# Audio tower on one core: the embedding of a group moved one round earlier, and the first expert tiles woven into the last rounds

## The chip, the cores and the metric

The kernel runs on 1 core of one Trainium2 chip. The core has five engines that each work through an instruction list of their own, in order: TensorE (PE, matmuls; PEld is its weight load), VectorE (DVE), ScalarE (ACT), GpSimd (POOL) and SyncE (SP, which here only starts DMAs). They meet through semaphores. The metric is device time in microseconds (us) from the first to the last instruction with what lies around it. The granted clock is the share of full speed at which TensorE ran; its two levels are 1.2 and 2.4 GHz.

## What is computed

The input is 128 audio sequences of 1000 x 16. The reference, cut to what matters:

```python
patches = x[:, idx, :].reshape(B, 124, 256)              # window 16, stride 8
y = patches @ W.T + b                                    # the embedding
h = layernorm(y) * gamma + beta
n = layernorm(h)                                         # without gamma, beta
q, k, v = n @ Wq.T + bq, n @ Wk.T + bk, n @ Wv.T + bv
h = h + softmax(q @ k.T / scale) @ v                     # 124 tokens a sequence
f = layernorm(h)
w = softmax(relu(f @ rw1 + rb1) @ rw2 + rb2)             # router over 6 experts
top_w, top_i = top_k(w, 2)
out = h + sum over the 2 chosen experts of softmax(top_w) * expert(f)
# expert: relu(f W1 + b1) -> relu(. W2 + b2) -> . W3 + b3, all 256 x 256, fp32
```

There are 128 x 124 = 15872 tokens, each routed to two experts.

## The kernel before

**Part A, the rounds.** The sequences are taken in G = 32 groups of four. A software pipeline runs over rounds; in round `it` stage s works on group it - s. In the kernel before there are five stages, 0 to 4, and 36 rounds, 0 to 35. The constant DRAIN is 33. Each engine's `step(it, group_of)` writes out the order of its work in a round by hand: `x0` is the group in stage 0 (or None), `x1` that in stage 1, and so on. What a group goes through:

- stage 0: ScalarE rounds the input to `xT_hi` (L840), VectorE makes the rest `xT_lo` (L1042), TensorE embeds into banks 6 and 7 (L566 with `tok_proj`), VectorE takes statistics from these banks (L1003, L1006), GpSimd raises them to the power -1/2 (`rstd`, L492 and L495), VectorE makes `y` (L1084) and `h` (L1091), statistics of `h`, `rstd` again, `nmr` (L1136), ScalarE makes the normed rows `xn1` (L918).
- stage 1: TensorE transposes `xn1` (L606), ScalarE evicts `xn1T` and its high half (L858, L862), VectorE makes the low half `xn1T_lo` (L1062), TensorE makes the query (L566 with `q_proj`, banks 0 and 1) and, at the end of the round, the value (banks 6 and 7, shared with the embedding); ScalarE evicts both (`qT` L896, `v_sb` L925).
- stage 2: scores (L615, bank 5), `negmax` (L1056), the exponentials `probs` (L878), their transposes (L688, bank 4) and eviction `pT` (L901), times the value (L710, banks 1 and 2), added to `h` (L1144), statistics, `rstd`; SP stores `h` to `out`.
- stage 3: ScalarE makes the rows to route, `rec` (L869); TensorE transposes them (L653, banks 3 and 4), ScalarE evicts `xn2T` (L885); hidden layer of the router (L696, bank 5), eviction `rhT` (L905), logits (L718); VectorE makes `lshift` (L1199).
- stage 4: ScalarE takes `pexp` (L849), VectorE the probabilities (L1206 and on) and the two chosen experts (`top_two`, L1221 and on), TensorE counts ranks (L674 to L680, bank 3), VectorE makes row numbers, and GpSimd scatters the group's rows into per-expert regions of DRAM, eight indirect DMAs a group (L503), part of them in the next round.

Rounds 0 to 27 also split the expert weights into high and low halves, three chunks a round up to round 3 and one a round after: ScalarE makes `half_w` (L910), VectorE the low part (L1131), SP stores it. In round 23 VectorE also chooses the expert whose first six tiles are computed early (`choose_early`). In round 0 `fold()` multiplies the query and key weights into one.

**Part B, the expert tiles.** 67 tiles of 512 routed rows follow. A tile t: SP loads its rows (`xg`), `turn(t)` transposes them (L747), `read_rows` and `rows_low` split them (L937 to L940, L1301), `first_layer(t)`, `second_layer(t)` (L758), `third_layer(t)` (L785), `rows_out` and `gate_rows`, and GpSimd adds the result into `out` by four indirect DMAs (L552), after all its scatters. In the kernel before, tile 0's `turn` and first two layers and tile 1's `turn` and first layer stand in rounds 33 to 35; then

```python
turn(2, 0); third_layer(0); second_layer(1)
for t in range(2, NT):
    first_layer(t, 2); turn(t + 1, 0); third_layer(t - 1); second_layer(t)
```

Tiles 0 to 5 belong to the expert chosen early. For the rows and weights from tile 6 on, SP needs a table that VectorE makes from the final counts (`tile_table_rows`, `tile_table_experts`, L1257 to L1298); SP writes it to DRAM (L428), reads it back (L430), waits for all scatters, and then loads the rows of tile 6 (L379).

## Time and profile before

| | us |
|---|---|
| median of 3 runs (1305.42 to 1306.99) | 1306.05 |
| the profiled execution | 1304.3 |
| its span, first to last instruction | 1302.5 |
| mean granted clock in it | 0.981 |
| busy PE / PEld / DVE | 1226.8 / 1076.0 / 1059.6 |
| busy ACT / POOL | 837.1 / 926.7 |

Part A ends at about 680 us, part B fills the rest. The durations below come from the one profiled execution. Matmuls are pipelined: a matmul's row covers its flight, and the next one starts before it ends, so the cost of a block of matmuls is read from its start to the start of the next block. The same holds for rows of VectorE and ScalarE to a smaller degree.

### The profile page before, as it was taken

The page shows a single profiled execution, that of the slowest core. Times are in us where ns is not written, and L with a number is a line of the kernel's source. Part 1 is how long each engine was busy: PE and PEld are TensorE (multiplying, and loading weights), DVE is VectorE, ACT ScalarE, POOL GpSimd, SP SyncE. Part 2 cuts the span into 40 slices and gives each one's busy share as a digit, 9 for nine tenths or more (in the row PEclk, how much of TensorE's full clock was granted, in tenths as well). Part 3 has the DMA queues.
Part 4 walks back from the last instruction along what each step waited for, and adds up shares of the span by engine and source line. Part 5 has one row for each costly group of instructions (what it writes and reads, how often), then busy time and mean ns, then how long its engine had stood idle before and what let it go on. Part 6 is the DMA issues. An engine that isn't in the chain of part 4 may idle for free.

```text
span 1302.5 us, 28239 instructions
## 1 busy us (share of the span) xinstructions
PE 1226.8 (94%) x7888; PEld 1076.0 (83%) x7888; DVE 1059.6 (81%) x3593; ACT 837.1 (64%) x1838; POOL 926.7 (71%) x740
## 2 busy tenths in 40 slices
PE   3899999999999989999879999999999999999994
PEld 3788888888888878888668898888888888888893
DVE  4689889989999989989688787878787877777783
ACT  1577667667667757756656666666767676666662
POOL 2127787788788777788878678677676767776776
PEclk8899999999999999999999999999999999999997
DMA  2234555544444434456568989776696787687755
GB/s 78 85 121 115 137 148 153 140 110 124 118 114 116 120 106 113 111 142 185 141 164 207 261 200 215 140 128 112 125 228 114 124 186 160 111 176 166 132 56 60
DMA packets 137192, 180.45 MB, mean 139 GB/s; under 512 B 38344, under 2 KB 103500, under 8 KB 137036
## 3 DMA queue, kind: packets, MB, share of 16 engines
q0 software_dynamic: 75456, 69.19, 32.7%
q1 hardware_dynamic: 60316, 108.67, 27.2%
q8 instruction: 64, 1.05, 0.3%
q10 hardware_dynamic: 1264, 0.79, 0.2%
q14 instruction: 92, 0.75, 0.2%
HBM read 159.01 MB, written 101.49 MB: 200 GB/s over the span
## 4 chain that ended last, share of the span: by engine, by line
PE 48%; DVE 1%; POOL 1%; ACT 1%; issue 1%; POOLq 0%; DMA 0%; DVEq 0%; ACTq 0%
PE bank L758 28%; PE bank L785 15%; PE bank L747 4%; POOL out L552 1%; PE bank L566 0%; PE bank L696 0%; ACT rec L869 0%; DVE h L1144 0%; PE bank L710 0%; DVE x_lo L1301 0%; DVE stats L1003 0%; POOLq L90 0%; DMA out<-yo,tail 0%; DVE h L1091 0%; ACT xn2T L885 0%
## 5 line engine op out<-in xcount | busy, mean ns | idle before, releaser
L552 POOL DMA_INDIRECT out<-yo,tail x268 | 434.5, 1621 | 168.1 <-issue 135.2
L503 POOL DMA_INDIRECT expert_rows<-rec,row_i x256 | 350.1, 1368 | 72.7 <-issue 65.5
L954 ACT ACTIVATE h2v<-bank,small 128x512 f32<-128x512 f32 x134 | 92.3, 690 | 206.9 <-PE bank L758 188.8
L785 PE MATMUL bank<-w_sb,h_hi 128*128 128x256 f32 x1072 | 208.7, 288 | 2.0 <-issue 2.0
L758 PE MATMUL bank<-x_hi,w_sb 128*128 128x512 f32 x536 | 177.6, 392 | 4.4 <-DVE x_lo L1301 4.4
L758 PE MATMUL bank<-h_hi,w_sb 128*128 128x512 f32 x536 | 177.1, 391 | 1.8 <-issue 1.8
L785 PEld LDWEIGHTS bank<-w_sb,h_hi 128*128 128x128 f32 x1072 | 171.3, 191 | 2.4 <-issue 2.4
L785 PE MATMUL bank<-w_sb,h_lo 128*128 128x256 f32 x536 | 151.4, 283 | 0.0
L918 ACT ACTIVATE xn<-h,nmr,rstd 124x256 f32<-124x256 f32 x128 | 66.4, 590 | 124.4 <-DVE nmr L1136 120.5
L758 PEld LDWEIGHTS bank<-x_hi,w_sb 128*128 128x128 f32 x536 | 101.3, 189 | 26.0 <-issue 4.8
L495 POOL TENSOR_TENSOR rstd<-vareps,neghalf 124x4 f32<-124x4 f32 x96 | 115.0, 1198 | 8.0
L758 PEld LDWEIGHTS bank<-h_hi,w_sb 128*128 128x128 f32 x536 | 100.9, 188 | 21.8 <-issue 2.1
L960 ACT ACTIVATE yo<-yo,gcol 128x256 f32<-128x256 f32 x268 | 113.9, 498 | 2.7 <-DVE yo L1332 2.7
L1316 DVE CAST h_hi<-h1v 128x512 fp32r<-128x512 f32 x134 | 61.6, 460 | 63.8 <-ACT h1v L947 60.7
L566 PE MATMUL bank<-tok_proj,xT_hi 128*124 128x256 f32 x512 | 101.6, 291 | 10.6 <-DVE xT_lo L1042 9.4
L492 POOL TENSOR_SCALAR vareps<-mv 124x4 f32<-124x4 f32 x96 | 22.7, 237 | 121.9 <-DVE mv L1006 63.7
L758 PE MATMUL bank<-h_lo,w_sb 128*128 128x512 f32 x268 | 105.0, 392 | 0.0
L758 PE MATMUL bank<-x_lo,w_sb 128*128 128x512 f32 x268 | 104.8, 391 | 0.0
L785 PEld LDWEIGHTS bank<-w_sb,h_lo 128*128 128x128 f32 x536 | 102.7, 192 | 0.0
L1301 DVE TENSOR_TENSOR h_lo<-h2v,h_hi 128x512 fp32r<-128x512 f32 x134 | 93.0, 694 | 4.6
L1301 DVE TENSOR_TENSOR h_lo<-h1v,h_hi 128x512 fp32r<-128x512 f32 x134 | 93.0, 694 | 4.6
L1316 DVE CAST h_hi<-h2v 128x512 fp32r<-128x512 f32 x134 | 58.3, 435 | 46.0 <-ACT h2v L954 40.5
(190 smaller groups left out, 3141.0 us busy)
## 6 DMA issues: line engine op xcount, KB each, us to landing
w_sb<-split_weights SPq DMA_DIRECT2D x189, 512.0 KB
xg<-expert_rows SPq DMA_DIRECT2D x67, 530.0 KB
out<-h SPq DMA_DIRECT2D x32, 496.0 KB
split_weights<-half_w SPq DMA_DIRECT2D x36, 256.0 KB
small<-in_esmall SPq DMA_DIRECT2D x67, 134.0 KB
x_in<-in_x SPq DMA_DIRECT2D x32, 250.0 KB
expert_rows<-pad_rows SPq DMA_DIRECT2D x9, 530.0 KB
raw_w<-in_eweights SPq DMA_DIRECT2D x36, 128.0 KB
```

The lines of the kernel that those rows point to most:

```text
L495: pool.tensor_tensor(rstd[0:TOK, which, :], vareps[0:TOK, which, :], neghalf[0:TOK, :], ALU.pow).then_inc(ready, 1)
L503: pool.indirect_dma_start(rows_dram, bass.IndirectOffsetOnAxis(ap=row_i[0:TOK, slot, j, k:k + 1], axis=0), rec[0:TOK, slot, j, :], None).t ...
L552: pool.indirect_dma_start(out, bass.IndirectOffsetOnAxis(ap=tail[:, t % TAILS, j, E8:].bitcast(I32), axis=0), yo[:, t % YO, j, :], None, c ...
L566: mm = pe.matmul(bank, lhs[a], rhs[b], start=(first and n == 0), stop=(last and n == 2))
L747: mm = pe.transpose(banks[at + c][:, j * P:(j + 1) * P], xg[:, t % SLOTS, j, c * P:(c + 1) * P], ident[:])
L758: mm = pe.matmul(banks[bank + m][:], w[:, n, c, wh, m * P:(m + 1) * P], act[:, c, :], start=(c == 0 and p == 0), stop=(c == DC - 1 and p = ...
L785: mm = pe.matmul(banks[6 + b][:, (j % 2) * D:(j % 2 + 1) * D], act[:, c, j * P:(j + 1) * P], w[:, 2, c, wh, :], start=(c == 0 and p == 0), ...
L918: act.activation(xn1[0:TOK, j, :], h[0:TOK, g % KEPT, j, :], ACT.Identity, bias=nmr[0:TOK, 0, j:j + 1], scale=rstd[0:TOK, 1, j:j + 1]).the ...
L954: act.activation(h2v[:, m, :], banks[4 + m][:], ACT.Relu, bias=small[:, t % SLOTS, DC + m:DC + m + 1]).then_inc(S["h2_v"], 1)
L960: act.activation(yo[:, t % YO, j, :], yo[:, t % YO, j, :], ACT.Identity, scale=gcol[:, t % YO, j:j + 1]).then_inc(S["y_gated"], 1)
L1301: v.tensor_tensor(lo, val, hi.bitcast(F32), ALU.subtract).then_inc(ready, 1)
L1316: v.tensor_copy(hi[:, m, :], val[:, m, :]).then_inc(s, 1)
```

## The change

**The embedding goes one round ahead.** The pipeline runs from round -2. A stage -2 (`xs`) holds `xT_hi` and `xT_lo`; a stage -1 (`xa`) holds the embedding, its statistics, its `rstd` and `y`; stage 0 keeps `h`, the second statistics, `nmr` and `xn1`. So in round it TensorE embeds group it + 1. The input is loaded three rounds ahead.

**Orders.** On TensorE the transposes of the rows to route stand behind the query instead of in front of it, directly before the ranks and the transposes of the probabilities. On ScalarE the exponentials stand in front of `rec`, the eviction `pT` in front of `qT`, and `xT_hi` behind `gexp`. On VectorE `xT_lo` stands behind `rinv`, the embedding's statistics behind `nmr`, and `y` behind the statistics of stage 2. On GpSimd the scatters are split 5, 2 and 1 around the three `rstd`. The value goes to banks 4 and 3 instead of 6 and 7.

**Tiles.** `turn(0)` is in round 31, tile 0's layers in rounds 32, 33 and 34, tile 1's `turn` and first two layers in rounds 33 to 35, `turn(2)` in round 34. The rows of tiles 0 and 1 are loaded in rounds 26 and 27, those of 2 and 3 in rounds 30 and 31. The loop begins at `first_layer(2)` with `turn(3)`, and the two parts of the table are made at t = 2 and t = 3 instead of 1 and 2.

**Constants.** Some of GpSimd's constants are made later, and the other engines wait for fewer of them. `tail` is allocated ahead of the tiles.

```diff
-            for it in range(G + DEPTH - 1):
+            for it in range(-2, G + DEPTH - 1):
...
 # SyncE
-                if it + 1 < G:
-                    load_x(it + 1, (slot_it + 1) % RING)
+                if 2 <= it + 3 < G:
+                    load_x(it + 3)
...
+                if DRAIN - 7 <= it < DRAIN - 5:
+                    early_rows(it - (DRAIN - 7))
...
                 if DRAIN - 3 <= it < DRAIN - 1:
-                    t = 2 * (it - (DRAIN - 3))
-                    early_rows(t)
-                    early_rows(t + 1)
+                    early_rows(it - (DRAIN - 3) + 2)
...
 # GpSimd
-                if x0:
-                    g, slot, rnd = x0
-                    wait_apart(pool, S["ln1"], g * LN1_N + 2 * GB, S["pool_passed"])
-                    inverse_std(0, S["rstd1"], g)
-                if x5:
-                    scatter(x5[0], range(4, 6))
...
                     inverse_std(1, S["rstd2"], g)
                 if x5:
-                    scatter(x5[0], range(6, 8))
+                    scatter(x5[0], range(5, 7))
+                if xa:
+                    g, slot, rnd = xa
+                    wait_apart(pool, S["ln1"], g * LN1_N + 2 * GB, S["pool_passed"])
+                    inverse_std(0, S["rstd1"], g)
+                if x5:
+                    scatter(x5[0], range(7, 8))
...
-                    scatter(g, range(4 if g < G - 1 else GB * TOPK))
+                    scatter(g, range(5 if g < G - 1 else GB * TOPK))
...
 # TensorE, in step
+                if it == DRAIN - 2:
+                    pe.wait_ge(S["ln1"], (G - 1) * LN1_N + 3 * GB)
+                    turn(0, 6)
+                if it == DRAIN - 1:
+                    first_layer(0, 6)
                 if it == DRAIN:
-                    pe.wait_ge(S["v_ready"], G * 2)
-                    turn(0, 6)
-                if x0:
+                    second_layer(0, 6, S["h1_v"], 1)
+                if it == DRAIN + 1:
+                    first_layer(1, 6)
+                if it == DRAIN + 2:
+                    second_layer(1, 4, S["rh_sb"], G - 1)
+                if xa:
...
-                if it == DRAIN + 1:
-                    first_layer(0, 6)
-                if it == DRAIN + 2:
-                    first_layer(1, 6)
-                if x3:
-                    g, slot, rnd = x3
-                    for c in range(DC):
...
 # (the query)
...
+                if x3:
+                    g, slot, rnd = x3
+                    for c in range(DC):
+                        if c == 0:
+                            bank_read(pe, (S["v_ready"], it - 2, (it - 2) * 2 + 2), (S["pos"], it - 5, (it - 5) * POS_N + 1))
+                        else:
+                            bank_read(pe, (S["v_ready"], it - 2, (it - 2) * 2 + 1), (S["pT_sb"], it - 3, it - 2))
...
+                if it == DRAIN:
+                    pe.wait_ge(S["h2_v"], 2)
+                    turn(1, 6)
                 if it == DRAIN + 1:
                     pe.wait_ge(S["av"], G * AV_N)
-                    turn(1, 1)
+                    turn(2, 1)
+                    third_layer(0)
                     pe.wait_ge(S["xn2T_sb"], G * 2)
-                    pe.wait_ge(S["rh_sb"], G)
-                    second_layer(0)
...
-                            into = banks[6 + pair][0:TOK, j * D:(j + 1) * D]
+                            into = banks[4 - pair][0:TOK, j * D:(j + 1) * D]
...
 # TensorE, after the rounds
-            turn(2, 0)
-            third_layer(0)
-            second_layer(1)
-            pe.wait_ge(S["pos"], (G - 1) * POS_N + 1)
             for t in range(2, NT):
-                first_layer(t, 2)
-                if t + 1 < NT:
+                first_layer(t, 0 if t == 2 else 2)
+                if t == 2:
+                    pe.wait_ge(S["pos"], (G - 1) * POS_N + 1)
+                    turn(3, 2)
+                elif t + 1 < NT:
+                    if t == 3:
+                        pe.wait_ge(S["h1_v"], 6)
                     turn(t + 1, 0)
                 third_layer(t - 1)
-                second_layer(t)
+                second_layer(t, 4, S["h2_v"], t * 2 - 1)
...
 # VectorE, in step: moved behind rinv, nmr and the statistics of stage 2
+                if xs:
+                    g, slot, rnd = xs
+                    v.wait_ge(S["xT_high"], g + 1)
+                    v.tensor_tensor(xT_lo[:], x_in[:, slot, :], xT_hi[:].bitcast(F32), ALU.subtract
+                                    ).then_inc(S["xT_low"], 1)
                 for n in chunks_of(it):
...
+                if it == DRAIN - 2:
+                    rows_low(0)
+                if xa:
+                    g, slot, rnd = xa
+                    statistics(0, lambda j: embedded(j), S["ln1"], g * LN1_N, g)
...
+                if it == DRAIN - 1:
+                    split(0, h1v, h1_hi, h1_lo, S["h1_v"], S["h1_split"])
+                if xa:
...
+                        v.scalar_tensor_tensor(out=y[R, j, :], in0=embedded(j), scalar=mv[R, 0, j, 0:1],
+                                               in1=gamma_bc[R, :], op0=ALU.subtract, op1=ALU.mult).then_inc(S["ln1"], 1)
...
 # VectorE, after the rounds
-            for t in range(1, NT):
+            rows_out(0)
+            split(1, h2v, h2_hi, h2_lo, S["h2_v"], S["h2_split"])
+            for t in range(2, NT):
...
-                if t == 1:
+                if t == 2:
                     tile_table_rows()
-                if t == 2:
+                if t == 3:
                     tile_table_experts()
```

## Rows read from the trace of the kernel before

**Rows 1.** Busy by stage, rounds 31 to 35: window, length, engines, clock, DMA

```profile
601.70:680.40 78.70, 67.43 (x418) 54.88 (x417) 59.45 (x279) 45.29 (x108) 62.69 (x53) 0.96 0.56 152
```

**Rows 2.** Timeline of TensorE, round 16: start, length, operation, idle before and its releaser

```profile
318.65 1.09 PE L653 MATMUL bank<-ident,rec 124*128 124x124 f32 x8
319.50 0.48 PE L566 MATMUL bank<-xn1T_hi,q_proj 128*128 128x496 f32 x1
...
322.28 0.18 PE L674 MATMUL bank<-picked,before 124*124 124x32 bf16 x1
...
322.71 0.68 PE L688 MATMUL bank<-ident,probs 124*125 124x124 f32 x4
323.22 1.83 PE L696 MATMUL bank<-xn2T,rw_sb 128*128 128x496 f32 x4
```

**Rows 3.** Timeline of VectorE in the same round

```profile
314.48 0.67 DVE L1042 TENSOR_TENSOR xT_lo<-x_in,xT_hi 128x500 fp32r<-128x500 f32 x1
...
316.77 1.25 DVE L1062 TENSOR_TENSOR xn1T_lo<-xn1T,xn1T_hi 128x496 fp32r<-128x496 f32 x2
...
319.81 1.41 DVE L1003 BATCH_NORM_STATS2 stats<-bank 124x6 f32<-124x256 f32 x4
...
324.22 1.67 DVE L1091 SCALAR_TENSOR_TENSOR h<-y,rstd,beta_bc 124x256 f32<-124x256 f32 x4 [1.13 <-POOL rstd L495]
...
329.45 0.41 DVE L1131 TENSOR_TENSOR half_w<-raw_w,half_w 128x256 fp32r<-128x256 f32 x1
...
333.58 0.67 DVE L1042 TENSOR_TENSOR xT_lo<-x_in,xT_hi 128x500 fp32r<-128x500 f32 x1
```

**Rows 4.** Timeline of ScalarE in the same round

```profile
325.09 0.67 ACT L905 ACTIVATE rhT<-bank,rb_col 128x496 f32<-128x496 f32 x1 [1.09 <-PE bank L696]
325.66 0.41 ACT L910 ACTIVATE half_w<-raw_w 128x256 fp32r<-128x256 f32 x1
```

**Rows 5.** Timeline of VectorE, round 32, which has no group in stage 0

```profile
622.67 0.19 DVE L1206 TENSOR_REDUCE psums<-pexp 124x4 f32<-124x32 f32 x1 [0.29 <-ACT pexp L849]
```

**Rows 6.** Timeline of TensorE, ranks of rounds 33 and 34, right behind L653

```profile
644.35 0.20 PE L674 MATMUL bank<-picked,before 124*124 124x32 bf16 x1 [1.18 <-ACT xn2T L885]
...
661.02 0.20 PE L674 MATMUL bank<-picked,before 124*124 124x32 bf16 x1 [0.50 <-ACT xn2T L885]
```

**Rows 7.** Timeline of GpSimd, two of the three powers of round 16

```profile
314.24 0.23 POOL L492 TENSOR_SCALAR vareps<-mv 124x4 f32<-124x4 f32 x1 [0.87 <-issue]
...
327.73 0.23 POOL L492 TENSOR_SCALAR vareps<-mv 124x4 f32<-124x4 f32 x1 [0.43 <-issue]
```

**Rows 8.** Timeline of TensorE, transposes of `xn1` opening rounds 1, 2, 3 and 6

```profile
33.31 2.77 PE L606 MATMUL bank<-ident,xn 124*128 124x124 f32 x8 [8.55 <-ACT xn L918]
...
49.00 2.68 PE L606 MATMUL bank<-ident,xn 124*128 124x124 f32 x8 [3.01 <-ACT xn L918]
...
67.01 0.66 PE L606 MATMUL bank<-ident,xn 124*128 124x124 f32 x2
...
120.41 0.67 PE L606 MATMUL bank<-ident,xn 124*128 124x124 f32 x2 [0.18 <-DVE h L1144]
```

**Rows 9.** Timeline of TensorE, transposes of `xn1` opening rounds 28 and 31

```profile
544.25 0.67 PE L606 MATMUL bank<-ident,xn 124*128 124x124 f32 x2 [0.32 <-DVE h L1144]
...
601.70 1.01 PE L606 MATMUL bank<-ident,xn 124*128 124x124 f32 x8
```

**Rows 10.** Timeline of TensorE, the first layer of tile 0 in round 34

```profile
655.10 0.47 PE L758 MATMUL bank<-x_hi,w_sb 128*128 128x512 f32 x1 [3.77 <-DVE x_lo L1301]
```

**Rows 11.** Timeline of SyncE: the table out, the rows of tiles 6 to 8

```profile
694.53 0.86 SPq L428 DMA_DIRECT2D tile_table<-t_coli  x1
...
705.08 2.92 SPq L379 DMA_DIRECT2D xg<-expert_rows  x3
```

**Rows 12.** Timeline of TensorE, the transposes of tiles 5 and 6

```profile
702.63 1.03 PE L747 MATMUL bank<-ident,xg 128*128 128x128 f32 x8
...
711.84 1.03 PE L747 MATMUL bank<-ident,xg 128*128 128x128 f32 x8
```

More of the change, by code:

```diff
@@ L598, in step @@
             def step(it, group_of):
-                x0, x1, x2, x3, x4 = (group_of(s) for s in range(DEPTH))
+                xa, x1, x2, x3, x4 = (group_of(s) for s in (-1, 1, 2, 3, 4))
+                if it == 1:
+                    pe.wait_ge(S["bv_ready"], 1)
                 if x1:
@@ L667, in step @@
                         mm.then_inc(S["q_ps"], 1)
+                if x3:
[5 more added lines that the diff above has]
+                            bank_read(pe, (S["v_ready"], it - 2, (it - 2) * 2 + 1), (S["pT_sb"], it - 3, it - 2))
+                        for j in range(GB):
+                            pe.wait_ge(S["xn2_ready"], g * GB + j + 1)
+                            mm = pe.transpose(banks[3 + c][:, j * TOK:(j + 1) * TOK],
+                                              rec[0:TOK, g % SENT, j, c * P:(c + 1) * P], ident[0:TOK, 0:TOK])
+                        mm.then_inc(S["xn2T_ps"], 1)
                 if x4:
@@ L766, in first_layer, with second_layer @@
                 layer(t, 0, bank, x_hi, x_lo, S["h1_v"], t * 2 - 1, S["h1_ps"])
-            def second_layer(t):
+            def second_layer(t, bank, read, count):
                 pe.wait_ge(w_loaded[t % WSLOTS][1], fetched(t))
                 pe.wait_ge(S["h1_split"], t * 4 + 4)
-                layer(t, 1, 4, h1_hi, h1_lo, S["h2_v"], t * 2 - 1, S["h2_ps"])
+                layer(t, 1, bank, h1_hi, h1_lo, read, count, S["h2_ps"])
             def third_layer(t):
@@ L862, in step @@
                         act.activation(xn1T_hi[:, c, :], xn1T[:, g % 2, c, :], ACT.Identity).then_inc(S["xn1T_sb"], 1)
+                if x2:
+                    g, slot, rnd = x2
+                    act.wait_ge(S["score_max"], g + 1)
+                    for j in range(GB):
+                        act.activation(probs[0:TOK, j, 0:TOK], banks[5][0:TOK, j * TOK:(j + 1) * TOK], ACT.Exp,
+                                       bias=negmax[0:TOK, j:j + 1], accum_out=probs[0:TOK, j, TOK:TOK + 1]
+                                       ).then_inc(S["probs_ready"], 1)
                 if x3:
@@ L953, in second_values @@
                     wait(act, S["h2_split"], t * 4 - 2 + 2 * m)
-                    act.activation(h2v[:, m, :], banks[4 + m][:], ACT.Relu,
+                    act.activation(h2v[:, m, :], banks[bank + m][:], ACT.Relu,
                                    bias=small[:, t % SLOTS, DC + m:DC + m + 1]).then_inc(S["h2_v"], 1)
@@ L1037, in step @@
             def step(it, group_of):
-                x0, x1, x2, x3, x4 = (group_of(s) for s in range(DEPTH))
-                if x0:
-                    g, slot, rnd = x0
-                    v.wait_ge(S["xT_high"], g + 1)
-                    v.tensor_tensor(xT_lo[:], x_in[:, slot, :], xT_hi[:].bitcast(F32), ALU.subtract
-                                    ).then_inc(S["xT_low"], 1)
+                xs, xa, x0, x1, x2, x3, x4 = (group_of(s) for s in range(-2, DEPTH))
                 if x4:
                     probabilities(*x4)
-                if it == DRAIN + 2:
-                    rows_low(1)
                 if x3:
@@ L1153, in step @@
                 if it == DRAIN:
-                    rows_low(0)
+                    rows_low(1)
             def choose_early(g, slot, rnd):
@@ L1337, in _ @@
             pipeline(step)
-            for t in range(1, NT):
+            rows_out(0)
+            split(1, h2v, h2_hi, h2_lo, S["h2_v"], S["h2_split"])
+            for t in range(2, NT):
                 split(t, h1v, h1_hi, h1_lo, S["h1_v"], S["h1_split"])
```

175 lines of the change are left out of this document (89 added, 86 removed).

## The prediction

> **What bounds the kernel now.** I read the page first, then busy time by stage, then one round of part A engine by engine in the timeline, then the same for the first rounds, the last rounds and the first tiles. Part B is TensorE's: its matmuls follow one another without a gap, a tile every 9.21 us [rows 12], and nothing in the diff changes a tile's work. Part A is the place.
>
> In the steady rounds (6 to 27) the timeline repeats every 19.10 us: VectorE's `xT_lo` of rounds 16 and 17 stand that far apart [rows 3]. In this round VectorE sits idle once, 1.13 us before `h`, for GpSimd's `rstd` [rows 3]. So its list takes 19.10 - 1.13 = 17.97 us, and it is the bound. TensorE waits at each round's opening for VectorE's `h` of stage 2 and for `xn1` [rows 8, 9]; where it ran almost unhindered, in rounds 3 to 5, a round took (120.41 - 67.01) / 3 = 17.8 us [rows 8]. GpSimd waits 0.87 and 0.43 us a round [rows 7], which leaves 17.8 us of work. Three engines lie within 0.2 us of each other, so the 1.13 us can be had only if nothing else is added to any of the three.
>
> The rounds 31 to 35 and what follows to the end of tile 1's second layer take 78.70 us, of which TensorE is busy 67.43 [rows 1]: 11.3 us are idle there.
>
> **The steady rounds.** The new order gives `rstd` of the embedding most of a round, so the 1.13 us go. Two things come.
>
> First, `xT_lo` stood between `lshift` and the probabilities and covered ScalarE's `pexp`. Now the probabilities follow directly. Round 32 had no `xT_lo` either, and there VectorE waited 0.29 us for `pexp` [rows 5]; with the 0.08 us by which consecutive rows otherwise overlap I take 0.37.
>
> Second, a loop through three engines closes: `xn1T_lo`, query, transposes of the rows to route, ranks, transposes of the probabilities, router layer, `rhT`, weight chunk on ScalarE, chunk on VectorE. In the kernel before, TensorE made the transposes in front of the query, whose 2.78 us (319.50 to 322.28) hid their eviction. Now ranks (bank 3) and probabilities (bank 4) stand right behind them in the banks that ScalarE still has to empty. Where that order occurred, in rounds 33 and 34, the ranks waited 1.18 and 0.50 us [rows 6]; the first time ScalarE was held up by the exponentials, which now come early, so I take 0.50 for the ranks and 0.07 more for the second bank. From the end of `xn1T_lo`: 0.10 handover, query 2.78, transposes 0.85 (318.65 to 319.50), wait 0.57, ranks 0.43, transposes 0.51, router layer 1.83 [rows 2], handover 0.04, `rhT` 0.57 until the chunk, chunk 0.41 [rows 4], handover 0.05: 8.14 us until VectorE may start its chunk. The handovers are estimates from the gap between the router layer's end and `rhT` (325.05 to 325.09). VectorE itself arrives earlier: from the end of `xn1T_lo` (318.02) to the chunk (329.45) it needs 11.43 us; the embedding's statistics, `y` and the wait (319.81 to 324.22, 4.41 us) leave that stretch, and `xT_lo` (0.59) enters it [rows 3], so 7.61. It waits 0.53 for its chunk, and behind that wait stand `nmr`, the statistics, `h` of stage 2, `y` and the logits, that is the next round.
>
> A round is 17.97 + 0.37 + 0.53 = 18.87 us, 0.23 less than now; over the 22 steady rounds, -5.1 us. Bounds: with no second wait 18.34, -16.7 us; with the ranks waiting 1.18 (0.68 more), 19.55, +9.9 us.
>
> A rule speaks against this step: the Trainium skill, page "Perfetto Trace Analysis", section "Optimizing Tensor Performance", has independent groups of matmuls rotate through different PSUM banks so that emptying one overlaps the next. The new order puts three groups into two banks; the trace agrees, with the two waits of [rows 6].
>
> Rounds 28 to 30 have no chunk. TensorE sets them: 17.8, plus the 0.57, plus up to 0.37 because the value product needs bank 1, whose query is now evicted behind `pT`. I take 18.55, three rounds 55.65 against 601.70 - 544.25 = 57.45 [rows 9]: -1.8 us.
>
> GpSimd's `rstd` of stage 1 must lie behind two scatters less than before; its list still takes 17.8 us and fits a round of 18.87, so its new split costs nothing. The DMA starts that move (input three rounds ahead, rows of tiles 0 and 1 four rounds earlier) stand in SP's list behind work that is done by then; covered, they cost nothing. One late input before round 30 goes with them; it is inside the 57.45.
>
> **The first rounds.** Today TensorE waits 8.55 us before round 1 and 3.01 before round 2, and after these waits eight transposes take 2.77 and 2.68 us instead of 0.85 [rows 2, 8]: the lower clock level. Afterwards a second embedding, at the lower level some 5 us (an estimate: twice the query's 2.78), stands in front of `fold()`, and it waits for `y` of group 0. So `fold()` and the query weights are about 9 us later, and the 8.55 us shrink to little: round 1 opens 1.8 us later, my estimate. Round 2 then loses the 3.01 us and the slow transposes (1.8): round 3 opens about 3 us earlier, with 63.6 to 64 for 67.01. But its successors no longer run free: rounds 3 to 5 take 3 x 18.8 = 56.4 for 53.4 [rows 8], +3.0. At round 6 the sum is 0, between -4 and +3.
>
> **The last rounds.** Tile work fills the 11.3 us of idle time, and the embedding of group 31 is done before (about 3.4 us, an estimate from the query's 2.78 for somewhat less work). Against it: in round 31 the query has only `turn(0)` in front of it and waits some 2.9 us for `xn1T_lo`; and tile 1's first layer in round 34 waits for `rows_low(1)` as tile 0's does now, 3.77 us [rows 10]. So 78.7 - 3.4 - 11.3 + 2.9 + 3.8 gives about 71 us to the end of tile 1's second layer, 8 earlier.
>
> This gain meets the table. Today it leaves VectorE at 694.5, 14.1 us behind that second layer (680.40); SP asks for the rows of tile 6 10.55 us later [rows 11], and their transposes run at 711.84, 31.4 behind it [rows 1, 12]. With the table made one tile later in the loop it comes 14.1 + 9.21 = 23.3 us behind. Counted from round 31's opening: table at 71 + 23.3 = 94.3 (now 92.8), rows asked at 104.9 (now 103.4), landed by 110.4 to 111.6 if the load takes 5.5 to 6.76, the whole stretch from 705.08 to 711.84. TensorE would be ready at 71 + 31.4 = 102.4. It waits some 8 us in front of `turn(6)`, which then comes at about 111 instead of 110.1; and after a wait of that length the clock is at its lower level, as in round 1, which costs 1 to 2 us more. I take +2 for rounds 31 to tile 6, between -5 (a quicker table) and +4. Behind tile 6 all goes in step with TensorE as now.
>
> **Sum.** 0 - 5.1 - 1.8 + 2 = -4.9, rounded to -5: the profiled execution, 1304.3 (span 1302.5), becomes 1299.3; the runs' median lies 1.75 above that execution, so 1306.05 - 5 = 1301.0 us.
>
> **Rivals.**
>
> *The table is quick.* By the time it is made, the loads of padding and of tiles 4 and 5 are long done, so the two small transfers may take half of 10.55 us. For: only GpSimd's traffic is left. Against: GpSimd's scatters run just then, as now. -5.3 more: 1295.7. The Trainium skill, page "DMA: Bandwidth & Descriptors", section "Anatomy of one DMA", gives a fixed cost of about 2 us for one DMA of GpSimd's path; two of these would make 4 us, an estimate, and the sum 1294.5; the trace does not agree, there the two took 10.55 [rows 11].
>
> *The chunk comes in time.* If ScalarE's evictions run ahead, the second wait is gone: TensorE's 18.55 is then the bound, -0.55 x 22 = -12.1 instead of -5.1: 1294. With a quick table too, 1288.7.
>
> *The evictions cost more (slower).* The wait of the ranks is 1.18 rather than 0.50 because ScalarE is still at `rec` or the exponentials. A round is 19.55, 22 of them +9.9 instead of -5.1, rounds 28 to 30 +2: 1318. The point from which it decides: 0.2 us more than I took, each round.
>
> *It doesn't do what it says.* GpSimd, with 17.8 us of 18.87, slips: each power waits for its statistics and then for a scatter in progress, and `nmr` waits for it instead of `h`. The round stays at 19.10: 1306.
>
> **Chances.** Forecast (1296 to 1305) 0.46; table quick or chunk in time, alone or together, 0.22; no change in the round 0.15; evictions 0.17. About 0.2% (2.6 us) is what a measurement of this kernel can tell from no change. Below 1303.4: 0.22 plus 0.38 of the forecast's 0.46, 0.60; within 2.6 us 0.22; above 0.18. The range runs from both gains together to the slow case's first half: 1286 to 1310. The forecast's own is 1296 to 1305.
>
> **What would show it.** Right: no wait of `h` for `rstd`; every steady round a wait of `psums` for `pexp` of 0.3, of the ranks for `xn2T` of about 0.5, and of VectorE's chunk for ScalarE's; a round of 18.9; one wait of 6 us or more in front of `turn(6)`, with a lower granted clock behind it. Wrong: rounds of 18.5 or less, or of 19.1 and more with `nmr` waiting for `rstd`; no wait in front of `turn(6)`; a round 6 that opens more than 4 us off 120.41.

## The result and the profile after

| | before | after |
|---|---|---|
| runs beside each other, median (lowest to highest), us | 1305.83 (1304.41 to 1306.99) | 1300.35 (1297.67 to 1301.32) |
| profiled span, us | 1302.5 | 1297.7 |
| TensorE busy, us | 1226.8 | 1223.9 |
| a steady round (median of rounds 6 to 27), us | 19.10 | 18.81 |

The ratio is 0.9957, with a 95 % interval from 0.9946 to 0.9968: about 5.6 us faster, well clear of the 0.2 % that a measurement can tell. Predicted was 1301.0. The span fell by 4.8 us. Cut at the places where the prediction cut it, the two traces differ like this (a round opens with TensorE's transposes of `xn1`, L615 after, L606 before):

| stretch | before, us | after, us | difference | predicted |
|---|---|---|---|---|
| start to round 6 | 120.41 | 123.68 | +3.27 | 0 (-4 to +3) |
| rounds 6 to 27 | 423.84 | 416.52 | -7.32 | -5.1 |
| rounds 28 to 30 | 57.45 | 55.74 | -1.71 | -1.8 |
| round 31 to the transposes of tile 6 | 110.14 | 109.32 | -0.82 | +2 |
| from there to the end | 590.66 | 592.44 | +1.78 | 0 |

The steady round first. The timeline of VectorE in round 16 answers [rows 3] (columns: start, length, engine and line, operation, in brackets the idle time ahead of it and what ended it):

```profile
314.85 0.19 DVE L1242 TENSOR_REDUCE psums<-pexp 124x4 f32<-124x32 f32 x1 [0.29 <-ACT pexp L858]
...
316.55 1.25 DVE L1082 TENSOR_TENSOR xn1T_lo<-xn1T,xn1T_hi 128x496 fp32r<-128x496 f32 x2
...
319.45 1.67 DVE L1098 SCALAR_TENSOR_TENSOR h<-y,rstd,beta_bc 124x256 f32<-124x256 f32 x4
...
325.89 0.43 DVE L1143 TENSOR_TENSOR half_w<-raw_w,half_w 128x256 fp32r<-128x256 f32 x1 [0.40 <-ACT half_w L932]
```

`h` no longer waits for `rstd` (1.13 before); in its place stand the two waits that the prediction named, 0.29 for `pexp` and 0.40 for the chunk. TensorE in the same round answers [rows 2]; the query comes first now, the rows' transposes behind it, and the ranks wait for ScalarE's eviction:

```profile
317.90 0.46 PE L573 MATMUL bank<-xn1T_hi,q_proj 128*128 128x496 f32 x1
...
320.69 1.01 PE L677 MATMUL bank<-ident,rec 124*128 124x124 f32 x8
322.05 0.20 PE L686 MATMUL bank<-picked,before 124*124 124x32 bf16 x1 [0.34 <-ACT xn2T L893]
...
322.49 0.68 PE L700 MATMUL bank<-ident,probs 124*125 124x124 f32 x4
323.00 1.83 PE L708 MATMUL bank<-xn2T,rw_sb 128*128 128x496 f32 x4
```

Just ahead of the first of these lines TensorE's weight load (PEld) of the query stands idle for 0.30 us; `xn1T_lo` ends at 316.55 + 1.25 = 317.80:

```profile
317.87 0.19 PEld L573 LDWEIGHTS bank<-xn1T_hi,q_proj 128*128 128x128 f32 x1 [0.30 <-issue]
```

That this is so in every round is seen in the table of waits for the window 123 to 500 us, 20 rounds (us in total, times, longest); the first line is nearly all this load ahead of the query:

```profile
PEld bank L573 <- issue: 7.7, 21, 1.4
PE bank L686 <- ACT xn2T L893: 6.8, 20, 0.3
PE bank L722 <- ACT qT L916: 4.5, 20, 0.2
DVE half_w L1143 <- ACT half_w L932: 9.7, 19, 0.7
DVE psums L1242 <- ACT pexp L858: 5.9, 20, 0.3
```

So TensorE waits some 0.3 us a round for VectorE ahead of the query, and VectorE 0.5 for ScalarE's chunk, which comes round from TensorE (9.7 us over 20 rounds): each waits for the other once a round, and neither is full. In between, `rhT` starts on ScalarE at 324.88, without idle time behind `qT` and 0.05 us behind the end of the router layer (323.00 + 1.83): the two ways round, by the router layer and by the evictions `pT` and `qT`, tie here, and no run tells which of them binds.

The first rounds answer [rows 8]. TensorE waits twice around the embedding of group 1 and the fold:

```profile
19.00 0.76 PE L573 MATMUL bank<-tok_proj,xT_hi 128*124 128x256 f32 x2 [4.04 <-DVE y L1175]
...
33.31 1.01 PE L599 MATMUL bank<-ones_r,qk_raw 128*128 128x1 f32 x4 [3.94 <-DVE qk_raw L1054]
...
35.90 1.89 PE L615 MATMUL bank<-ident,xn 124*128 124x124 f32 x8
...
67.00 1.01 PE L615 MATMUL bank<-ident,xn 124*128 124x124 f32 x8
```

Behind the first wait the granted clock is 0.54, for most of the window the 1.2 GHz level, where it was 1.00 ahead of it (window, length, busy time of TensorE, its weight loads, VectorE, ScalarE and GpSimd, clock, DMA share, GB/s):

```profile
9.00:15.00 6.00, 5.87 (x28) 5.69 (x28) 0.00 (x0) 0.00 (x0) 0.00 (x0) 1.00 0.53 190
19.00:25.00 6.00, 6.00 (x29) 6.00 (x30) 3.95 (x14) 0.00 (x0) 1.89 (x3) 0.54 0.00 0
```

Round 2 opens at 48.58 and takes 18.42 us. In it the product with the value waits for `qT`, and behind that wait the clock is at 0.65:

```profile
60.78 2.49 PE L722 MATMUL bank<-v_sb,pT 125*124 125x256 f32 x8 [1.89 <-ACT qT L916]
```

```profile
60.78:65.60 4.82, 4.82 (x21) 4.40 (x22) 4.62 (x17) 2.85 (x7) 1.27 (x2) 0.65 0.59 193
```

The end of part A answers [rows 10 to 12]. TensorE, tiles 1 to 6:

```profile
651.80 0.47 PE L777 MATMUL bank<-x_hi,w_sb 128*128 128x512 f32 x1 [2.97 <-DVE x_lo L1337]
...
691.47 1.03 PE L766 MATMUL bank<-ident,xg 128*128 128x128 f32 x8
697.80 0.47 PE L777 MATMUL bank<-h_hi,w_sb 128*128 128x512 f32 x1 [2.43 <-issue]
705.26 1.09 PE L766 MATMUL bank<-ident,xg 128*128 128x128 f32 x8 [1.73 <-DMA xg<-expert_rows]
712.94 0.50 PE L777 MATMUL bank<-x_hi,w_sb 128*128 128x512 f32 x1 [0.97 <-DMA w_sb<-split_weights]
```

SyncE issues meanwhile (issue time and its length; below it the line of ScalarE that held up 697.80):

```profile
670.10 10.74 SPq L428 DMA_DIRECT2D expert_rows<-pad_rows  x6
683.05 3.42 SPq L371 DMA_DIRECT2D small<-in_esmall  x2
692.49 0.29 SPq L434 DMA_DIRECT2D tile_table<-t_coli  x1
696.54 0.25 SPq L436 DMA_DIRECT2D tab<-tile_table  x1
700.55 3.20 SPq L385 DMA_DIRECT2D xg<-expert_rows  x3
```

```profile
694.59 1.26 ACT L972 ACTIVATE h1v<-bank,small 128x512 f32<-128x512 f32 x2 [3.37 <-DMA small<-in_esmall]
```

The stage itself is shorter: from round 31 to the end of tile 1's second layer it took 72.76 us with TensorE busy for 64.44, where [rows 1] has 78.70 and 67.43:

```profile
595.94:668.70 72.76, 64.44 (x391) 52.18 (x389) 52.48 (x250) 44.35 (x106) 53.16 (x44) 0.93 0.47 124
```

Of these 5.9 us only 0.8 are left at tile 6: the way from there to tile 6 takes 36.56 us (668.70 to 705.26) instead of 31.44. On it TensorE waits 2.43 for tile 4's small weights (through ScalarE) and 1.73 for the rows of tile 6, and behind it 0.97 for that tile's weights. SyncE asks for the rows of tile 6 only when the table is back and GpSimd's last scatter has landed. By the semaphore updates in the trace the table is back at 699.25 and the last scatter lands at 699.28; the rows are asked for at 700.55. Here the two tie.

### The profile page after: what moved, and what is told of

Read it like the earlier page. It is cut to its first block, busy times and chain, and to the rows that moved or that the text cites. A ratio compares the mean times of both kernels' runs of the same rounds, so it can differ in the third digit from the quotient of the medians.

```text
span 1297.7 us, 28243 instructions
## 1 busy us (share of the span) xinstructions
PE 1223.9 (94%) x7888; PEld 1075.5 (83%) x7888; DVE 1060.7 (82%) x3593; ACT 842.6 (65%) x1838; POOL 917.2 (71%) x740
## 4 chain that ended last, share of the span: by engine, by line
PE 82%; ACT 7%; DVE 4%; issue 3%; DMA 1%; POOL 1%; SPq 1%; POOLq 0%; ACTq 0%; DVEq 0%
PE bank L777 27%; PE bank L573 20%; PE bank L804 14%; PE bank L722 4%; PE bank L766 4%; PE bank L624 4%; ACT qT L916 3%; PE bank L615 2%; PE bank L730 2%; ACT xn2T L893 1%; PE bank L700 1%; ACT pT L909 1%; PE bank L652 1%; PE bank L677 1%; DMA expert_rows<-rec,row_i 1%
## 5 line engine op out<-in xcount | busy, mean ns | idle before, releaser
L510 POOL DMA_INDIRECT expert_rows<-rec,row_i x256 | 354.4, 1384 | 72.6 <-issue 59.2
L573 PE MATMUL bank<-tok_proj,xT_hi 128*124 128x256 f32 x512 | 104.2, 297 | 13.2 <-DVE xT_lo L1139 9.1
L502 POOL TENSOR_TENSOR rstd<-vareps,neghalf 124x4 f32<-124x4 f32 x96 | 102.4, 1066 | 8.0
L573 PE MATMUL bank<-v_proj,xn1T_hi 128*124 128x256 f32 x512 | 95.8, 288 | 0.0
```

Of the source, the lines that this page charges most:

```text
L502: pool.tensor_tensor(rstd[0:TOK, which, :], vareps[0:TOK, which, :], neghalf[0:TOK, :], ALU.pow).then_inc(ready, 1)
L510: pool.indirect_dma_start(rows_dram, bass.IndirectOffsetOnAxis(ap=row_i[0:TOK, slot, j, k:k + 1], axis=0), rec[0:TOK, slot, j, :], None).t ...
L573: mm = pe.matmul(bank, lhs[a], rhs[b], start=(first and n == 0), stop=(last and n == 2))
```

## The experiments

The theory to test has three parts. In the steady rounds a **loop** sets the time: `xn1T_lo`, query, rows' transposes, ranks, router layer, `rhT`, chunk, and back on VectorE to the next `xn1T_lo`. In the first rounds the fold stands too late behind the second embedding. At the end the **table** of tiles takes back what the moved tile work wins. The rivals for the rounds: VectorE's own list, or TensorE's own list, is the bound and the waits are slack; for the end: the late small weights are a delay of their own. Every kernel is the changed one with the edit shown, cut to what matters. The ratios are to the kernel before, measured beside it (the changed kernel's is 0.9957); where a gain is given against the changed kernel, it is the difference to its median of 1300.35, which agrees with the ratios to some 2 us.

| kernel | median, us | ratio, 95 % interval | steady round, us |
|---|---|---|---|
| chunk_early | 1291.73 | 0.9882, 0.9862 to 0.9903 | 18.48 |
| cover | 1294.81 | 0.9917, 0.9902 to 0.9932 | 18.49 |
| rows_first | 1341.97 | 1.0282, 1.0267 to 1.0297 | 20.37 |
| order_back | 1300.95 | 0.9961, 0.9948 to 0.9975 | 19.01 |
| exps_behind | 1329.64 | 1.0193, 1.0179 to 1.0207 | 19.82 |
| ring | 1280.07 | 0.9800, 0.9782 to 0.9818 | 17.98 |
| fold_split | 1292.33 | 0.9903, 0.9889 to 0.9917 | 18.80 |
| small_first | 1301.67 | 0.9973, 0.9963 to 0.9982 | 18.80 |
| table_small | 1300.90 | 0.9970, 0.9958 to 0.9982 | 18.81 |
| early7_small | 1294.70 | 0.9929, 0.9916 to 0.9943 | 18.80 |
| ring_fold | 1270.42 | 0.9745, 0.9730 to 0.9759 | 17.98 |
| all3 | 1265.07 | 0.9699, 0.9686 to 0.9712 | 17.99 |

**chunk_early: take the chunk out of the loop.**

```diff
 # ScalarE, step()
     rec ...
+    if it >= DEPTH: chunk_high(it)      # half_w[:, n % RING, 0, :]
     xn2T, gexp, xT_hi, pT, qT, rhT ...
-    for n in chunks_of(it): half_w[:, n % RING, 0, :] ...
```

> From round 5 on, ScalarE converts the weight chunk straight behind `rec`, in the 1.0 us in which it waits for the transposed rows, instead of behind `rhT`. Loop theory (VectorE's chunk waits for a chain that goes round through the query, the ranks, the router layer and ScalarE): VectorE's wait of about 0.4 us in front of `half_w` is gone from the steady rounds, the loop is open, and the next bound is TensorE with some 18.55 us; 22 rounds of 18.80 become 18.55, 5.5 us less, about 1295 us. Rival (TensorE's own list is already the bound, VectorE's wait is only slack): the wait goes, another takes its place, rounds stay at 18.80, 1300 us.

The round fell to 18.48, the run by 8.6 us against the changed kernel. VectorE's wait for its chunk is gone and so is TensorE's ahead of the query. The same window's waits, 20 rounds:

```profile
PEld bank L573 <- issue: 1.7, 2, 1.4
PE bank L686 <- ACT xn2T L902: 6.8, 20, 0.3
PE bank L722 <- ACT qT L925: 4.5, 20, 0.2
DVE psums L1248 <- ACT pexp L865: 6.2, 21, 0.3
```

In the changed kernel the query starts 0.10 us behind the end of `xn1T_lo` (317.80, 317.90), here 0.63 behind it (313.05 + 1.25 = 314.30, 314.93). The loop theory holds, the rival is out: moving one ScalarE instruction whose result TensorE never reads shortened TensorE's round by 0.33 us (0.25 expected).

**cover: open the loop at another place.**

```diff
 # ScalarE, step()
-    pexp; xn1T (2x); xn1T_hi (2x)
+    xn1T (2x); pexp; xn1T_hi (2x)
 # VectorE, step()
-    probabilities(*x4); nmr; negmax; xn1T_lo
+    negmax; probabilities(*x4); nmr; xn1T_lo
```

> VectorE takes `negmax` in front of the probabilities, so that `pexp` is made behind it, and ScalarE evicts `xn1T` in front of `pexp`, in time in which it idles. If the exposed `pexp` is a full term of the round, as the prediction had it: the 0.30 us wait is gone, `xn1T_lo` starts 0.3 us earlier, and the exponentials, `rec` and the rows' transposes come up to 1 us earlier, so the ranks' wait of 0.34 goes too; the round falls to TensorE's 18.5, about 8 us less over the rounds 4 to 31, 1292 us. Rival (VectorE's chunk waits for ScalarE anyway, and takes back what is won in front of it): the wait at `half_w` grows by what the probabilities gain, the round stays within 0.1 us of 18.80, 1298 to 1300 us.

The same 18.49, though VectorE still waits for its chunk (0.65 in this round, timeline of VectorE):

```profile
322.07 0.42 DVE L1145 TENSOR_TENSOR half_w<-raw_w,half_w 128x256 fp32r<-128x256 f32 x1 [0.65 <-ACT half_w L934]
```

So two different cuts of the loop lead to the same next bound, and in both TensorE is left with only its two waits for ScalarE, for `xn2T` and `qT`: 18.48 us is TensorE's own order with these in it. One step of the expectation failed: the ranks' wait stayed at 0.34 although `rec` came earlier. It is the eviction right behind the transposes, not ScalarE being late: ScalarE now waits for the transposes 37.1 us in 20 rounds, 20.9 in the changed kernel. The median fell less than with chunk_early, by 5.5 us; the profiled execution of cover lost time behind the steady rounds, in round 31 (20.05 us to the next opening against 17.35 in chunk_early), where the query waits 2.22 us. Why it waits there was not tried.

**rows_first, order_back, exps_behind: the two orders, one by one and together.** rows_first puts TensorE's transposes of `rec` back ahead of the query, exps_behind puts ScalarE's exponentials back behind the eviction of `xn2T`, order_back does both.

```diff
 # TensorE, step(): rows_first, order_back
+    if x3: transposes of rec
     if x1: query
-    if x3: transposes of rec
 # ScalarE, step(): exps_behind, order_back
-    probs (4x); rec (4x); xn2T (2x)
+    rec (4x); xn2T (2x); probs (4x)
```

> Undoes one part alone: TensorE transposes the rows to route in front of the query again; the exponentials stay in front of `rec` on ScalarE. Loop theory: the transposes wait for `rec`, which ends some 2.5 us behind the embedding, the query starts 2.6 us later and the ranks 1.4 us later, and with them router layer, chunk and VectorE; a round of about 20.2 us, some 35 us more over the rounds 4 to 30, about 1335 us. Rival (VectorE's list sets the round, the order on TensorE matters little): under 0.3 us a round, at most 1308 us.

> Undoes two parts together: the rows are transposed in front of the query and ScalarE makes the exponentials behind the eviction of the transposed rows; the embedding stays one group ahead, the tile work stays where it is. Loop theory: `rec` is ready about 1.2 us behind the embedding, the query starts that much later, but the ranks find their bank empty; the chunk comes about 0.2 us later than with the new orders, a round of 18.9 to 19.1, 1303 to 1308 us. Rival (the embedding's move is the whole gain and the two new orders are worth nothing or cost): 18.7 us or less, 1298 us or less.

> The fourth corner beside the changed kernel, rows_first and order_back: the rows are transposed behind the query, but ScalarE makes the exponentials behind the eviction of the transposed rows. Loop theory: that eviction now comes behind the query, the exponentials behind it end some 1.3 us later than the transposes of the probabilities want them, and router layer, chunk and VectorE come as much later; a round of about 20.1 us, 1330 to 1338 us. Rival (only the transposes' place matters, the exponentials' does not): 18.8 us, 1300 us.

In rows_first TensorE waits for `rec` in front of the query; in exps_behind the transposes of the probabilities wait for them and stretch from 0.68 to 1.32 us (timelines of TensorE, first rows_first, then exps_behind):

```profile
316.44 0.72 PE L665 MATMUL bank<-ident,rec 124*128 124x124 f32 x2 [1.15 <-ACT rec L884]
```

```profile
317.43 1.32 PE L700 MATMUL bank<-ident,probs 124*125 124x124 f32 x4 [0.23 <-ACT probs L891]
```

VectorE's chunk is late in all four kernels, and TensorE's next opening follows its start by nearly the same time in each. After: 325.89 - 311.73 = 14.16, of 18.81, leaves 4.65. order_back: 327.60 - 313.30 = 14.30, of 19.01, leaves 4.71. exps_behind (round 15): 321.46 - 306.39 = 15.07, of 19.82, leaves 4.75. rows_first (round 15): 324.91 - 309.24 = 15.67, of 20.37, leaves 4.70. This fits the loop but does not test it: in cover, where the loop is open, the rest is 4.68 as well (322.07 to 326.75). The chunk and TensorE's product with the value both stand behind ScalarE's `qT`, and from that product TensorE takes 5.48 to 5.51 us without a gap to the next opening in each of these kernels and in chunk_early. What shows the loop is chunk_early, and the longer rounds of rows_first and exps_behind are waits for `rec` and for the exponentials that are added to it.

The other thing that the four kernels show is what the parts are worth. With the embedding one group ahead and both old orders the round is 19.01, with both new ones 18.81, with one of either 19.8 and 20.4. The two orders belong together; as a pair they give 0.2 us of the round's 0.29, the embedding ahead, with all else that order_back keeps, 0.1. The new orders without the embedding ahead were not run. In the run's time the pair hardly shows: order_back's interval overlaps that of the changed kernel (1303 to 1308 us were expected). The profiled spans differ by 2.9 us: the pair wins 3.5 in the rounds 6 to 27 (416.52 against 420.03) and order_back has 0.8 back in the rounds 28 to 30 (54.91 against 55.74). Rounds 29 and 30 have no chunk; there the old orders are the better ones, with 17.98 and 17.95 us a round against 18.48 and 18.49, as the ranks do not wait.

**ring: the wait that is left.** chunk_early and cover, and

```diff
 # TensorE, step()
     for m in range(DC):
         query, half m
+        if m == 0: transposes of rec
-    transposes of rec
```

> chunk_early and cover together, and TensorE transposes the rows to route between the two halves of the query. Theory (with either of the two alone TensorE's own order is the bound, 18.48 us a round, of which 0.34 is the ranks' wait for the eviction of the transposed rows): the second half of the query hides that eviction, the wait is gone, a round of 18.1 to 18.2 us over some 27 rounds, 9 us less than with one of the two, about 1283 us. Rival (TensorE is full without that wait, or `rec` is not ready in the middle of the query): 18.4 us or more, 1290 us and above.

The ranks follow the query's second half without a wait (timeline of TensorE):

```profile
307.82 1.01 PE L669 MATMUL bank<-ident,rec 124*128 124x124 f32 x8
308.59 0.47 PE L573 MATMUL bank<-xn1T_hi,q_proj 128*128 128x496 f32 x1
...
310.01 0.18 PE L693 MATMUL bank<-picked,before 124*124 124x32 bf16 x1
```

17.98 us a round: 0.50 less than with either part alone. All of it lies between the query's start and the transposes of the probabilities: 4.01 us here (306.43 to 310.44), 4.51 in chunk_early (314.93 to 319.44). The idle row of 0.34 is not the whole price of the eviction. From start to start the transposes cost 1.36 us in the changed kernel (320.69 to 322.05) and 0.85 in the kernel before [rows 2]: the other 0.17 is the flight of the last transposes, which the next block otherwise covers. The two first parts together without the third were not tried.

**fold_split: the first rounds.**

```diff
 # TensorE, step()
+    if it == 0: fold()          # up to the first count of fold_ps
     if xa: embedding of group it + 1
-    if it == 0: fold()
+    if it == 0: fold_rest()     # from the wait for fold_sb on
 # VectorE, step()
+    if it == 0: reciprocal; fold()      # ahead of xT_lo
     ...
-    if it == 0: reciprocal; fold(); low halves
+    if it == 0: fold_rest(); low halves
```

> Cuts `fold()` in two: TensorE does its first part in front of the embedding of group 1, in the 4 us in which it waits for `y` of group 0, VectorE folds it in its idle 2.8 us of round 0, and the rest stays where it was. Theory (the first rounds lost what they did because the fold stands behind the second embedding): round 1 opens some 6 us earlier, at 29 to 30 instead of 35.9, and round 6 at 117.5 to 119 instead of 123.7; about 1295 us. Rival (something else, the weight chunks' loads or VectorE's three chunks a round, sets the pace of rounds 1 to 4): round 1 opens earlier, round 6 does not, 1300 us.

The fold now starts at 14.72, right behind the embedding of group 0, and round 1 opens at 27.86 instead of 35.90 (TensorE, and the windows around the embedding of group 1):

```profile
14.72 1.89 PE L582 MATMUL bank<-wk_raw,wq_raw 128*128 128x256 f32 x8
...
27.86 2.68 PE L619 MATMUL bank<-ident,xn 124*128 124x124 f32 x8 [0.89 <-ACT xn L946]
```

```profile
9.00:15.00 6.00, 5.72 (x30) 5.72 (x31) 0.03 (x1) 0.03 (x1) 0.00 (x0) 1.00 0.55 192
15.00:21.00 6.00, 6.00 (x43) 5.10 (x42) 5.36 (x17) 0.59 (x1) 1.28 (x2) 1.00 0.00 0
```

Round 6 opens at 116.43, 7.25 us earlier, and the whole run is 8.0 us shorter. That is more than expected (round 6 at 117.5 to 119), and the clock fits the excess: without the idle 4 us it stays at 1.00 through the embedding of group 1, which takes 3.6 us (19.17 to 22.74) where it took 5.85 (19.00 to 24.85). Around round 1's opening it falls here too, to 0.50 from 27.86 to 31.00. The rival, that loads or chunks set the pace there, is out.

**small_first, table_small, early7_small: the end of part A.**

```diff
 # SyncE: all three
+    wait y_dve 4; load_small(4)
     six writes of padding rows
-    load_small(4); load_small(5) ...
+    load_small(5) ...
 # VectorE: table_small
     if t == 2:
         tile_table_rows()
+        tile_table_experts()
-    if t == 3:
-        tile_table_experts()
 # early7_small
-EARLY = 6, DECIDE = 19
+EARLY = 7, DECIDE = 21
```

> SyncE asks for the small weights of tile 4 in front of the six writes of padding rows instead of behind them. Theory (the table sets `turn(6)`, the late small weights only hide part of its wait): ScalarE's 3.4 us wait in tile 4 and the 2.4 us in front of its second layer are gone, the wait in front of `turn(6)` grows by about as much, from 1.7 to some 4 us; no change, 1300 us. Rival (the small weights are a delay of their own): the wait at `turn(6)` stays, 2.4 us less, 1298 us.

> The same, and VectorE also makes the table of tiles one tile earlier, in one piece. Theory: the table leaves VectorE 7 to 8 us earlier, but SyncE still waits for the last scatters, issued up to 692.4 and landed some 5 us later; the rows of tile 6 are asked for at about 697.5 instead of 700.5 and `turn(6)` comes 2.5 to 3.5 us earlier; 1297 us. Rival (the scatters do not bind): 5 us, 1295 us; other rival (TensorE is behind anyway): 1300 us.

> small_first, and seven tiles instead of six of the expert that is chosen early (the choice is made two groups later), so that the table of tiles is first needed by `turn(7)`. Theory (what the tile work in rounds 31 to 35 wins is lost again in front of the table): the wait in front of `turn(6)`, 5.3 us in small_first, is gone, the rows of tile 7 are there in time, 4 to 5 us less than small_first, about 1297 us. Rival (the wait moves on to tile 7, or the later choice holds up SyncE in front of the last inputs): 1300 us or more.

In small_first tile 4's wait for its small weights went, and the one in front of tile 6 grew from 1.73 to 5.27; the run did not change (TensorE, and the window behind it, with the columns as above):

```profile
707.79 1.94 PE L768 MATMUL bank<-ident,xg 128*128 128x128 f32 x8 [5.27 <-DMA xg<-expert_rows]
```

```profile
707.79:712.00 4.21, 4.21 (x23) 4.21 (x24) 1.43 (x4) 2.23 (x4) 3.59 (x3) 0.59 1.07 303
```

Behind one wait of 5.27 the granted clock is 0.59; in the changed kernel, behind the same time in smaller pieces, it is 1.00 (705.26 to 709.00). So the small weights are no delay of their own, and the lower clock that the prediction put there appears.

In table_small the table left VectorE early, and it made no difference, which I had not expected (2.5 to 3.5 us). SyncE sent it at 687.30 and read it back at 699.38, hardly earlier than small_first's 699.51:

```profile
674.04 11.10 SPq L430 DMA_DIRECT2D expert_rows<-pad_rows  x6
...
687.30 1.66 SPq L436 DMA_DIRECT2D tile_table<-t_coli  x1
699.38 0.23 SPq L438 DMA_DIRECT2D tab<-tile_table  x1
```

Its 1.3 KB now stand close behind six writes of 530 KB, whose issue ends at 685.1, and the first transfer takes 12.1 us instead of the changed kernel's 4.05. The trace's DMA packets show where it stood: the table's packets of 20 bytes begin at 696.90, 9.6 us behind the issue and behind the landing of the last padding rows at 695.48. In the changed kernel the padding had landed at 692.36, ahead of the table's issue, and the table's packets begin 1.7 us behind that issue. The Trainium skill, page "DMA: Bandwidth & Descriptors", section "Queues, rings and completion order", says that each DMA engine consumes the descriptors of a ring in the order in which they stand there; the 9.6 us agree.

So it is not VectorE that limits the table here but the queue with the padding rows. The last scatter, which I had expected to bind, stands close behind: it lands at 701.02, the table is back at 701.50, and the rows are asked for at 702.56. By these numbers a table out of that queue would win half a us before the scatter sets the time; this was not tried.

early7_small does without the table for one tile more. The wait is gone and the tiles follow at TensorE's pace (9.22 us, as in [rows 12]):

```profile
691.00 1.03 PE L768 MATMUL bank<-ident,xg 128*128 128x128 f32 x8
700.22 1.03 PE L768 MATMUL bank<-ident,xg 128*128 128x128 f32 x8
709.44 1.04 PE L768 MATMUL bank<-ident,xg 128*128 128x128 f32 x8
```

7.0 us less than small_first, 5.7 less than the changed kernel by the medians (3.7 by the ratios): about the 5.9 us that the tile work in rounds 31 to 35 had gained and the wait for tile 6's rows had taken back. With tile 6 among the early ones neither the table nor the last scatter is waited for, so this run does not part the two.

**ring_fold and all3: together.**

> ring and fold_split together. If the two gains lie in different stages and neither takes the other's: 1280.1 - 8.0 = 1272 us, round 1 at 28, round 6 at 113. If the first rounds, once early, wait for the weight chunks' loads: round 6 at 115 or later, 1275 us.

> ring, fold_split and early7_small together. If all three gains lie in different stages: 1268 us. Against it: rounds of 18.0 us bring the last scatters of GpSimd, which take 1.6 us each, no earlier than before, and the table's rows with them; the gain of early7_small then shrinks, 1271 us.

The gains add up. ring_fold takes 1270.42 (1272 expected), and round 6 opens at 111.36. From 1300.35 ring takes 20.3, fold_split 8.0 and early7_small 5.7; their sum gives 1266.4, measured 1265.07 (1268 expected), which is 3 % below the kernel before.

## Why the prediction came out as it did

The total was met to 0.7 us, but that is luck in part: the mechanism of the steady rounds was right, and four terms of the sum missed by +3.3, -2.2, -2.8 and +1.8 us and cancelled.

- **The steady rounds: right in mechanism, sized 2.2 us too small.** `rstd`'s wait went; `pexp` (an idle 0.29, as in [rows 5]) and the chunk (0.49 a round over the 20 rounds for 0.53) came. The loop has the length that was worked out: from the end of `xn1T_lo` to the chunk 8.09 us (317.80 to 325.89) for 8.14. The ranks' idle time was 0.34, not 0.50, as the evictions that I took it from had ScalarE still at other work; but the sum adds blocks from start to start, and so the eviction cost 0.51, near the 0.57 taken. The round is 18.81, not 18.87, and the rest of the difference lies around the choice of the early expert, where two rounds (23 and 24) take 39.78 us instead of 41.48.
- **The cause given for the loop was half wrong.** I wrote that the old place of the transposes hid their eviction and that the new one makes the wait. order_back has the old place and a chunk that is later still (14.30 against 14.16): with the exponentials behind, the query waits for `rec` instead. The chunk waits with the old orders too, so its wait comes with VectorE being early, that is with the embedding's move, and not from the new orders alone.
- **TensorE as the next bound at 18.55: right.** Measured 18.48 in two kernels; the rounds 28 to 30 take 18.58 on average, the first 18.77 and the other two 18.48 and 18.49.
- **The first rounds: wrong by 3.3 us.** The step that failed is "round 3 opens about 3 us earlier, with 63.6 to 64 for 67.01": it opened at 67.00. 0.8 us of that is round 1, which opened at 35.90 (35.1 predicted). I had seen that the fold would stand behind an embedding that waits for `y`; I had missed that the fold itself then waits another 3.94 us for VectorE, which has `y` of group 1 in front of its half. The 5 us for that embedding at the lower clock level were 5.85. Round 1 then lost the 3.01 us as predicted (12.68 for 15.69). The other 2.2 us is round 2, which was to lose 1.8 us of slow transposes and took 18.42 for 18.01: its transposes, in pieces that wait for `xn`, still take 1.97 us (48.58 to 50.55), and the product with the value waits 1.89 us for `qT` and then runs at the lower level. Why `qT` is late there was not tried. Rounds 3 to 5 took 56.68 (56.4 predicted).
- **The last rounds: 2.8 us better than forecast, the sizes off.** The second layer of tile 1 ended 72.8 us behind round 31's opening (71 predicted), and the table was issued 96.6 behind it (94.3). Its trip with the wait for the scatters took 8.06 us (10.55 taken), so the rows were asked for at 104.6, where 104.9 was predicted. What came out better is the rest: the rows were there 4.71 us later (5.5 to 6.76 taken), and the 1 to 2 us for a lower clock behind `turn(6)` did not come. The single wait of 6 us or more was there in pieces, 2.43, 1.73 and 0.97, and the granted clock stayed at 1.00; small_first joins them to 5.27 and brings tile 6 to 111.5 us behind round 31's opening (707.79 - 596.25), where 111 was predicted.
- **The 10.55 us were not two transfers.** In the kernel before the table's write landed at 700.30 (5.8 us), the read-back at 703.60 (3.3 us) and the last scatter at 703.81; 1.3 us later SyncE asked for the rows. So the rival of the quick table could not have won 5.3 us: in the changed kernel the last scatter lands 6.8 us behind the table's issue, whatever the table does. The Trainium skill's fixed cost of some 2 us for a DMA (page "DMA: Bandwidth & Descriptors", section "Anatomy of one DMA", cited in the prediction for GpSimd's path) stands against 4.05 for the write and 2.7 for the read-back in the changed kernel, which SyncE issues.
- **"Behind tile 6 all goes in step": missed by 1.8 us.** 1.3 of it is tile 6 itself, 10.53 us to the next tile's transposes (705.26 to 715.79) for 9.21; in it stands the first layer's wait of 0.97 for weights, which SyncE asks for behind the same table. Tile 8 and the end of the run add 0.2 each.
- The Trainium skill's rule on rotating PSUM banks (page "Perfetto Trace Analysis", section "Optimizing Tensor Performance", cited in the prediction) is borne out: with another group of matmuls between the transposes and the ranks, ring has no wait there, where the changed kernel has 0.34.

## What to carry to other kernels

When three engines are within a few tenths of each other and the idle times are small on each, follow one item round through all of them: a loop can be longer than every list in it, and then the cheapest cure is an instruction off to the side (here a weight conversion on ScalarE) that sits in it for no reason. Test it by moving that one instruction out and looking at a round on an engine that never reads its result. A fixed distance from the loop's last link to the end of the round is no test: here it was as long in a kernel whose loop was open. And a gain in a stage is worth nothing until all the transfers that gate the next stage are found: a big write ahead of a tiny, urgent one in the same queue is one, and here the last scatters landed within half a us of the table.

## What was not expected of the hardware

The same 1.3 KB write took 4.05 us in the changed kernel, 11.7 us behind the issue of 3.2 MB of padding rows on its queue, 5.64 in small_first (693.87 to 699.51), 7.8 us behind it, and 12.1 in table_small, 2.2 us behind it. And the clock did not fall behind three waits of 2.43, 1.73 and 0.97 us at the end of part A, but did behind one of 5.27 there in small_first; in the changed kernel it also fell behind single waits of 1.89 (0.65 from 60.78 to 65.60) and 2.97 (0.59 from 651.80 to 656.00), so the length of the wait alone does not tell.
